# The shared expert's second layer cut into twelve pieces that run between the expert tiles, its gating moved to VectorE, and one PSUM bank for the turned tile

**Trace summary.** One profiled execution on the slowest core, in us unless ns is written; L12 is line 12 of the kernel. 1 busy time (PEld: TensorE's weight loads), 2 busy tenths in 40 slices (PEclk: granted clock), 3 DMA queues, 4 the chain that ended last, 5 costly groups with the idle time before them and its releaser, 6 DMA issues.

```text
span 1996.8 us, 46972 instructions
## 1 busy us (share of the span) xinstructions
PE 1707.8 (86%) x14448; PEld 1249.5 (63%) x14448; DVE 1845.8 (92%) x3074; ACT 1582.8 (79%) x4189; POOL 1575.9 (79%) x1286
## 2 busy tenths in 40 slices
PE   5888888888899888988899888988898889978984
PEld 3656665655666666665666666655666666655874
DVE  4899999998999999998899999997999999997665
ACT  5888888878888888878788888878888888864453
POOL 0899989986788888875788888885788888893574
PEclk8999999999999999989899999999999999998997
DMA  2000000000000000000000000000000000005113
GB/s 55 1 1 0 0 0 0 0 0 1 1 0 0 0 0 0 0 1 1 1 0 0 0 0 0 0 1 1 2 0 0 0 0 0 0 15 165 35 51 93
DMA packets 25810, 21.25 MB, mean 11 GB/s; under 512 B 6166, under 2 KB 22316, under 8 KB 25740
## 3 DMA queue, kind: packets, MB, share of 16 engines
q1 hardware_dynamic: 22988, 14.74, 2.5%
q0 software_dynamic: 2752, 5.64, 1.1%
HBM read 15.46 MB, written 4.92 MB: 10 GB/s over the span
## 4 chain that ended last, share of the span: by engine, by line
PE 31%; DVE 14%; ACT 11%; POOL 11%; issue 8%; DVEq 1%; DMA 1%; POOLq 0%; SPq 0%; ACTq 0%
PE ups L1464 12%; POOL gring L401 7%; DVE hring L961 7%; PE yps L1441 5%; PE mm L1404 4%; ACT U L484 4%; DVE hring L971 3%; ACT nrm L560 2%; ACT decay L542 2%; PE mm L1396 2%; POOL y_rows L454 1%; POOL U L447 1%; PE ups L1470 1%; ACT nmr L557 1%; DVE xD L855 1%
## 5 line engine op out<-in xcount | busy, mean ns | idle before, releaser
L401 POOL TENSOR_TENSOR gring<-hring,crep 128x1024 f32<-128x1024 f32 x576 | 1364.3, 2369 | 230.0 <-DVE hring L971 146.7
L484 ACT ACTIVATE U<-v,Bn 128x256 f32<-128x256 f32 x2176 | 896.6, 499 | 0.0
L961 DVE TENSOR_TENSOR_SCAN hring<-decay,hcar,ups 128x512 f32<-128x512 f32 x663 | 793.7, 1259 | 14.1 <-PE ups L1464 14.1
L1464 PE MATMUL ups<-ident,U 128*128 128x128 f32 x4608 | 729.4, 284 | 18.5 <-ACT U L484 7.0
L1464 PEld LDWEIGHTS ups<-ident,U 128*128 128x128 f32 x4608 | 551.7, 150 | 229.2 <-issue 152.3
L971 DVE TENSOR_TENSOR_SCAN hring<-decay,hcar,ups 128x256 f32<-128x256 f32 x978 | 663.2, 729 | 31.2 <-ACT decay L542 15.9
L1441 PE MATMUL yps<-gring,sel 128*32 128x256 f32 x4608 | 371.4, 394 | 117.2 <-POOL gring L401 114.5
L1441 PEld LDWEIGHTS yps<-gring,sel 128*32 128x32 f32 x4608 | 91.3, 108 | 219.9 <-POOL gring L401 176.5
L1404 PE MATMUL mm<-imix,yT 128*128 128x256 f32 x544 | 129.0, 380 | 0.0
L1470 PEld LDWEIGHTS ups<-ident,hcaT 72*128 72x128 f32 x816 | 125.6, 194 | 0.0
L1470 PE MATMUL ups<-ident,hcaT 72*128 (+1 forms) x816 | 116.0, 211 | 0.0
(11 more groups left out here) (256 smaller groups left out, 2082.9 us busy)
## 6 DMA issues: line engine op xcount, KB each, us to landing
decay<-in_We SPq DMA_DIRECT2D x12, 384.0 KB, 7.0
decay<-in_We SPq DMA_DIRECT2D x12, 192.0 KB, 6.8
gring<-y_rows SPq DMA_DIRECT2D x8, 256.0 KB, 5.0
xmid<-in_hidden SPq DMA_DIRECT2D x8, 128.0 KB, 3.3
h_rows<-U SPq DMA_DIRECT2D x4, 256.0 KB, 3.2
out<-xmid SPq DMA_DIRECT2D x8, 128.0 KB, 1.9
U<-h_rows,nx POOLq DMA_INDIRECT x43, 2.8
y_rows<-U,nx POOLq DMA_INDIRECT x43, 2.3
```

Of the source, the lines that this page charges most:

```text
L401: nc.gpsimd.tensor_tensor(gring[:, g % 4, :, :], hring[:, g % 4, :, :], crep[:, b, q:q + 1, :].to_broadcast([128, 4, T]), ALU.mult).then_i ...
L484: last = A(U[:, q, tt, :, 32 * n:32 * n + 32], v[:, b, tt, :].rearrange("p (k d) -> p k d", k=8), ACT.Copy, scale=Bn[:, b, tt, 4 * q + n:4 ...
L961: V.tensor_tensor_scan(hring[:, g % 4, 2 * k:2 * k + 2, :].rearrange("p j t -> p (j t)"), decay[:, tile // 2, b, :, :].rearrange("p j t -> ...
L1464: last = MM(ups[:, bank, at:at + 128], U[:, q, tt, 4 * blk + j, :], ident[:, :], start=True, stop=not state, is_transpose=True, skip_group ...
```

**Old kernel.**

| | before |
|---|---|
| median of three runs | 1996.68 us |
| profiled execution, its own time | 1998.6 us |
| its span in the trace | 1996.8 us |
| busy: TensorE, VectorE, ScalarE, GpSimd | 1707.8, 1845.8, 1582.8, 1575.9 us |
| list of rows ready, first gather issued | 1848.84 us |
| seventh gather issued | 1857.50 us |
| idle of GpSimd between it and the first scatter, ended by the copy of tile 0's result | 11.3 us |
| one turn of a tile on TensorE | 0.11 us |
| last scatter issued | 1973.75 us |

**Reference program.**

```python
def _L0_ffn_ref(x, Ws1, bs1, Ws2, bs2, We1, be1, We2, be2, Wr, br):
    D = 128; E = 12; HS = 2 * D; HR = 3 * D; TAU = 1.5
    def _geglu(h):
        a, g = jnp.split(h, 2, axis=-1)
        return a * jax.nn.gelu(g, approximate=False)
    xf = x.reshape(-1, Dm)                      # 2048 tokens
    ys = _geglu(xf @ Ws1 + bs1) @ Ws2 + bs2     # shared expert
    logits = (xf @ Wr + br) / TAU
    top_val, top_idx = jax.lax.top_k(logits, 2)
    top_w = jax.nn.softmax(top_val, axis=-1)
    onehot = jax.nn.one_hot(top_idx, E, dtype=x.dtype)
    w = jnp.einsum('nke,nk->ne', onehot, top_w)
    h = jnp.einsum('nd,edh->enh', xf, We1) + be1[:, None, :]
    act = _geglu(h)
    yE = jnp.einsum('enh,ehd->end', act, We2) + be2[:, None, :]
    yr = jnp.einsum('end,ne->nd', yE, w)
    return (ys + yr).reshape(B, T, Dm)
```

**Patch.** Of the four second layers of the shared expert only the first stays ahead of the tiles. The other three are cut in four pieces each, one for every 128 tokens, and issued after the second layer of tiles 1, 4, 7, ... 34, into the second bank of `yps`. That bank was one of two into which gathered tiles were turned in alternation; now all are turned in bank 0, so that a turn waits for the copy of the tile before. The copies out (`shared_y`) and the additions to the residual (`base`) follow at tiles 10, 22 and 34. The gating of the first four halves moves from GpSimd to VectorE: one in the wait for the rank matmuls, two in the wait for the list of rows, one behind it. The GELU outputs of the first six halves get buffers of their own, so that ScalarE does not wait for the gating, and the sixth first layer moves ahead of the matmuls that form the list.

```diff
--- before.py
+++ after.py
@@ -42,6 +42,7 @@
 NSH = 2 * NC
 AHEAD = 6
 NSP = 4
+PIECES = tuple(range(1, 37, 3))
 RING = 8
 
 
@@ -261,6 +262,7 @@
         we = gflat[:, 0:3 * EW].rearrange("p (s f) -> p s f", s=3)
         ysh = (v[:, 0, :, :], v[:, 1, :, :], xD[:, 0, :, :], xD[:, 1, :, :])
         gel = xT[:, :, :]
+        gelu_of = tuple(y.rearrange("p u w -> p (u w)") for y in ysh) + 2 * (gel[:, 0, :], gel[:, 1, :])
         xTs = gy[:, :, :].rearrange("p k t -> p (k t)")[:, 0:3 * 128].rearrange("p (s t) -> p s t", s=3)
         actw = xm[:, :, :].rearrange("p k w -> p (k w)")[:, 0:3 * HR].rearrange("p (s k t) -> p s k t", s=3, k=3)
         rows = delta[:, :, :].rearrange("p k d -> p (k d)")[:, 0:6 * DM].rearrange("p (k b d) -> p k b d", k=3, b=NB)
@@ -435,10 +437,6 @@
                     x = slice(c * NTT + b * NT, c * NTT + (b + 1) * NT)
                     pool.wait_ge(h_mod, c * NB + b + 1)
                     G(hm[:, x, :], hm[:, x, :], each(rows[:, 1, b, :], NT), ALU.add).then_inc(h_row, 1)
-
-            for n in range(NSP):
-                pool.wait_ge(s_gelu, 2 * n + 2)
-                G(shg[n // 2][:, n % 2, :], shg[n // 2][:, n % 2, :], gel[:, n % 2, :], ALU.mult).then_inc(s_act, 1)
 
             def gather(j):
 
@@ -764,23 +762,23 @@
             def shared_gelu(n):
 
                 act.wait_ge(s_mm, n + 1)
-                if n >= 2:
+                if n >= NSP + 2:
                     act.wait_ge(s_act, n - 1)
-                A(gel[:, n % 2, :], ups[:, 2 + n % 2, :], ACT.Gelu, bias=bs1s[:, 2 + n % 2:3 + n % 2]).then_inc(s_gelu, 1)
+                A(gelu_of[n], ups[:, 2 + n % 2, :], ACT.Gelu, bias=bs1s[:, 2 + n % 2:3 + n % 2]).then_inc(s_gelu, 1)
                 if n < NSP:
                     A(shg[n // 2][:, n % 2, :], ups[:, n % 2, :], ACT.Identity, bias=bs1s[:, n % 2:n % 2 + 1]).then_inc(s_gelu, 1)
 
             def shared_y(c):
 
                 act.wait_ge(s_dn, c + 1)
-                A(ysh[c][:, :, :].rearrange("p u w -> p (u w)"), mm[:, c % 2, :], ACT.Copy).then_inc(s_y, 1)
+                A(ysh[c][:, :, :].rearrange("p u w -> p (u w)"), (yps[:, 1, :] if c else mm[:, 0, :]), ACT.Copy).then_inc(s_y, 1)
 
             def x_tile(j):
 
                 act.wait_ge(t_T, j + 1)
                 if j >= 3:
                     act.wait_ge(t_a, j - 2)
-                A(xTs[:, j % 3, :], yps[:, j % 2, 0:128], ACT.Copy).then_inc(t_x, 1)
+                A(xTs[:, j % 3, :], yps[:, 0, 0:128], ACT.Copy).then_inc(t_x, 1)
 
             def gelus(j):
 
@@ -817,24 +815,23 @@
             weights_T(2)
             weights_T(3)
             shared_gelu(4)
+            shared_gelu(5)
             act.wait_ge(id_mm, 1)
             A(idsb, yps[0:NTL, 0, 0:128], ACT.Copy).then_inc(id_sb, 1)
-            shared_gelu(5)
             shared_y(0)
             shared_gelu(6)
             shared_gelu(7)
-            shared_y(1)
             x_tile(0)
             x_tile(1)
-            shared_y(2)
             gelus(0)
-            shared_y(3)
             for j in range(NTL):
                 if j + 2 < NTL:
                     x_tile(j + 2)
                 if j + 1 < NTL:
                     gelus(j + 1)
                 y_out(j)
+                if j in PIECES[3::NTT]:
+                    shared_y(1 + PIECES.index(j) // NTT)
             for c in range(NC):
                 act.wait_ge(y_in[c], 32)
                 for k in range(NTT):
@@ -1235,9 +1232,13 @@
 
             def shared_act(n):
 
+                if n < NSP:
+                    dve.wait_ge(s_gelu, 2 * n + 2)
+                    V.tensor_tensor(shg[n // 2][:, n % 2, :], shg[n // 2][:, n % 2, :], gelu_of[n], ALU.mult).then_inc(s_act, 1)
+                    return
                 dve.wait_ge(s_gelu, NSP + n + 1)
-                dve.wait_ge(s_act, NSP)
-                V.scalar_tensor_tensor(shg[n // 2][:, n % 2, :], ups[:, n % 2, :], bs1s[:, n % 2:n % 2 + 1], gel[:, n % 2, :],
+                dve.wait_ge(h_row, NC * NB)
+                V.scalar_tensor_tensor(shg[n // 2][:, n % 2, :], ups[:, n % 2, :], bs1s[:, n % 2:n % 2 + 1], gelu_of[n],
                                        ALU.add, ALU.mult).then_inc(s_act, 1)
 
             dve.wait_ge(r_e, 1)
@@ -1255,6 +1256,7 @@
             V.tensor_tensor(wt[:, :, 0:NE], wt[:, :, 0:NE], wtb, ALU.add).then_inc(r_w, 1)
 
 
+            shared_act(0)
             dve.wait_ge(r_rank, 1)
             counts = mm[:, 1, NE * NRT:NE * NRT + NE]
             V.tensor_tensor(over, counts.rearrange("p (e o) -> p e o", o=1).to_broadcast([128, NE, 16]),
@@ -1301,7 +1303,8 @@
             dve.wait_ge(own, 2)
             V.tensor_scalar(eid.bitcast(U32), eidf, NE - 1.0, None, ALU.min).then_inc(own, 1)
 
-            shared_act(4)
+            shared_act(1)
+            shared_act(2)
             dve.wait_ge(id_T, 1)
             V.tensor_scalar(rowu.bitcast(U32), yps[:, 1, 0:NTL], 0.25, None, ALU.add).then_inc(r_id, 1)
             dve.wait_ge(r_id, 1)
@@ -1313,7 +1316,7 @@
             dve.wait_ge(r_id, 4)
             V.tensor_scalar(hidx.bitcast(U32), tok, 0.0, None, ALU.max).then_inc(r_id, 1)
 
-            for n in range(5, NSH):
+            for n in range(3, NSH):
                 shared_act(n)
 
             def base(c):
@@ -1352,8 +1355,10 @@
                 last.then_inc(t_act, 1)
                 if j + 2 < NTL:
                     weights(j + 2)
-                if j in (6, 9, 12, 15):
-                    base((j - 6) // 3)
+                if j == 6:
+                    base(0)
+                if j in PIECES[3::NTT]:
+                    base(1 + PIECES.index(j) // NTT)
 
             dve.wait_ge(s_base, NC)
             for c in range(NC):
@@ -1738,21 +1743,24 @@
                 MM(ups[:, k, :], ws1[:, 128 * k:128 * k + 128], hTf[:, c, :], start=True, stop=True)
                 MM(ups[:, 2 + k, :], ws1[:, HS + 128 * k:HS + 128 * k + 128], hTf[:, c, :], start=True, stop=True).then_inc(s_mm, 1)
 
-            def shared_down(c):
-
-                pe.wait_ge(s_act, 2 * c + 2)
-                if c < 2:
-                    pe.wait_ge(w_Ts, NC)
-                else:
-                    pe.wait_ge(s_y, c - 1)
-                for x in range(NTT):
-                    MM(mm[:, c % 2, 128 * x:128 * x + 128], wTs[c][:, 128 * x:128 * x + 128], be2s[:, :], start=(x == 0), stop=False,
+            def shared_down(c, *xs):
+
+                o = yps[:, 1, :] if c else mm[:, 0, :]
+                if 0 in xs:
+                    pe.wait_ge(s_act, 2 * c + 2)
+                    if c < 2:
+                        pe.wait_ge(w_Ts, NC)
+                    else:
+                        pe.wait_ge(s_y, c)
+                for x in xs:
+                    MM(o[:, 128 * x:128 * x + 128], wTs[c][:, 128 * x:128 * x + 128], be2s[:, :], start=(x == 0), stop=False,
                        skip_group_check=True)
-                for x in range(NTT):
+                for x in xs:
                     for k in range(2):
-                        last = MM(mm[:, c % 2, 128 * x:128 * x + 128], shg[c][:, k, 128 * x:128 * x + 128], ws2[:, k, :],
+                        last = MM(o[:, 128 * x:128 * x + 128], shg[c][:, k, 128 * x:128 * x + 128], ws2[:, k, :],
                                   start=False, stop=(k == 1), skip_group_check=True)
-                last.then_inc(s_dn, 1)
+                if NTT - 1 in xs:
+                    last.then_inc(s_dn, 1)
 
             pe.wait_ge(f_con, 16 * 3)
             shared_up(0)
@@ -1783,6 +1791,7 @@
             weights_T(2)
             weights_T(3)
             shared_up(4)
+            shared_up(5)
             for m in range(NASG):
                 if m % 8 == 0:
                     pe.wait_ge(r_lo, m // 8 + 1)
@@ -1791,16 +1800,15 @@
             last.then_inc(id_mm, 1)
             pe.wait_ge(id_sb, 1)
             TR(yps[:, 1, 0:NTL], idsb, ident[0:NTL, 0:NTL]).then_inc(id_T, 1)
-            shared_up(5)
 
             def turn(j):
 
                 pe.wait_ge(got[j % RING], 16 * (j // RING + 1))
-                if j >= 2:
-                    pe.wait_ge(t_x, j - 1)
+                if j:
+                    pe.wait_ge(t_x, j)
                 else:
                     pe.wait_ge(r_id, 1)
-                TR(yps[:, j % 2, 0:128], xg[:, j % RING, :], ident[:, :]).then_inc(t_T, 1)
+                TR(yps[:, 0, 0:128], xg[:, j % RING, :], ident[:, :]).then_inc(t_T, 1)
 
             def up(j):
 
@@ -1825,28 +1833,27 @@
                 pe.wait_ge(t_wd, j + 1)
                 if j >= 2:
                     pe.wait_ge(t_y, j - 1)
-                else:
-                    pe.wait_ge(s_y, NC - 1 + j)
+                elif j == 0:
+                    pe.wait_ge(s_y, 1)
                 for k in range(3):
                     last = MM(mm[:, j % 2, 0:128], actw[:, j % 3, k, :],
                               we[:, j % 3, 2 * HR + 128 * k:2 * HR + 128 * k + 128], start=(k == 0), stop=(k == 2))
                 last.then_inc(t_dn, 1)
 
```

(7 more changed lines are left out.)

**Forecast.** GpSimd was taken to pace the tiles at about 2.57 us each, so the first scatter sets the end; it comes 9.3 us sooner, the rest moves along unchanged and pieces cost nothing: 1987.4 us, range 1984.5 to 1991.0.

**After the run.** Change in run time: -0.43%.

The changed kernel takes 1988.37 us (median of six runs, 1987.96 to 1989.94), the kernel before beside it 1996.33 us (1995.77 to 1997.08). The ratio is 0.9957 with a 95% interval of 0.9946 to 0.9968: faster by 0.43%, 8.0 us by the medians. Timed again, it came out at 1989.58 against 1996.81 us, ratio 0.9956 (0.9942 to 0.9970).

What follows compares the result with a forecast made beforehand.

Steps and rivals of the forecast that it cites:

- The main cause: Prologue ahead of the first scatter: three of four shared second layers, 3.06 us each, leave TensorE, 9.2 us in all.
- GpSimd paces the tiles: Tile loop: gather and scatter issues on GpSimd cost about 2.57 us a tile, so the first scatter sets the end.
- the last two first layers and the copies of the weights: Start of tiles: layers 6 and 7 and the first weights' copies bound it, first matmuls at about 1855.3 instead of 1861.69.
- The shorter ranking: Ranking ahead of the tiles: without GpSimd's gating the first comparison shortens from 2.30 us, but TensorE gives back only about 0.7.
- The start: Ahead of the loop: first scatter at about 1859.5 us instead of 1868.8, 9.3 us sooner, later scatters moving along unchanged.
- No charge for the pieces: Tile loop: twelve pieces of 0.77 us, one every third tile, leave TensorE at 2.38 us, under 2.57, costing nothing.
- One bank for the turn: Tile loop: each turn waits for the previous tile's copy, which should be done, as it stands a tile earlier on ScalarE.
- The feared slowdown to 2.9 us a tile: Tile loop: bank wait and pieces add 0.33 us a tile, 13.9 us against 9.3, giving 2001 us; chance of slower 0.03.

**Why the prediction was right.**

The forecast was 1987.4 us, in a range of 1984.5 to 1991.0; measured were 1988.37 us, 8.0 less than before, at a ratio of 0.9957 (0.9946 to 0.9968).

**The main cause.** Three of the shared expert's four second layers, 3.06 us each on TensorE, no longer stand between the list of rows and the first scatter. With the three put back whole, and everything else as changed, the kernel took 1992.85 us, ratio 0.9988 (0.9977 to 0.9998). That takes back 4.7 us of the gain by the medians and 6.2 by the ratios, of 8.0 and 8.6. In the trace the first scatter then goes 45.7 us after the first shared matmul, against 36.3 changed and 46.5 before (1.6 us of the 45.7 belong to a stretch of TensorE at half its clock).

**GpSimd paces the tiles: right.** The forecast took a tile to cost the time of one gather and one scatter issue on GpSimd, so that an earlier first scatter moves the whole loop. The 36 tiles between the first scatter and the one behind the last gather take 97.4 us before and 97.0 and 97.3 in two traces of the changed kernel. With the moved pieces left out altogether they still take 97.3. That is 2.7 us a tile, not the 2.57 of the forecast, which does not matter, as it is the same on both sides. Part of it is VectorE's doing: the timeline of the changed kernel shows an issue beside the copies of the first tile's weights, behind four of 0.94 to 0.96 us with no copy beside them.

```profile
1852.25 0.94 POOL L445 DMA_INDIRECT U<-h_rows,nx  x1 [0.30 <-issue]
...
1853.14 0.56 DVE L1339 COPY gring<-decay 128x768 f32 x1 [0.33 <-issue]
1853.50 1.21 POOL L445 DMA_INDIRECT U<-h_rows,nx  x1 [0.30 <-issue]
1853.62 0.36 DVE L1340 COPY gring<-decay 128x390 f32 x1
```

The Trainium skill, page "SBUF — State Buffer", section "SBUF: two separate sides", says that while VectorE runs an fp32 copy from SBUF to SBUF, GpSimd is locked out of a port that the two share and cannot write its DMA descriptors. The rows agree, 1.21 against 0.94 us.

**Where the time of the start went.** From the first shared matmul to the first scatter, 10.26 us fell away. TensorE is through with the list of rows 1.77 us sooner (at 1844.80 us, 22.89 behind that matmul, instead of 1846.93, 24.66 behind). Behind that point it has 3 x 3.06 + 1.91 = 11.09 us less to do, the 1.91 being the sixth first layer, but the first scatter comes only 8.49 us sooner from there. Of the 2.60 us between the two, 2.05 are waits, for the copy of the first turned tile and for the first tile's weights (timeline of the changed kernel; the wait stands in brackets):

```profile
1852.34 0.30 PE L1811 MATMUL yps<-ident,U 128*128 128x128 f32 x1 [0.93 <-ACT gy L781]
...
1853.76 1.60 PE L1823 MATMUL ups<-gy,gring 128*128 128x128 f32 x12 [1.12 <-DVE gring L1339]
```

The second of them decides: the chain of waits runs from the eighth first layer over ScalarE and VectorE to the copy of those weights. The forecast had said that the last two first layers and the copies of the weights would bound the start, and that is right.

**The shorter ranking: right in kind, mis-sized.** The forecast gave it 0.7 us, on the reasoning that TensorE would be the one to wait for. It is 1.45 us at the first gather. The forecast looked at one slowed operation, a comparison of 2.30 instead of 1.21 us; three are shorter in the changed kernel, 0.17, 0.88 and 1.22 us instead of 1.18, 1.97 and 2.30. With the gating back on GpSimd the first gather returns to the very time it had before (26.57 us after the first shared matmul, 25.12 changed), and the first of the three, on 12 elements, takes 1.18 us again. The Trainium skill, page "SBUF — State Buffer", section "Who interferes with whom", has the rule that a VectorE instruction with two inputs in SBUF contends with a GpSimd instruction that reads SBUF; this trace agrees. The forecast was right that the sixth first layer takes some of this back: behind the list instead of ahead of it, the list is ready another 1.2 us sooner, but the first scatter goes 0.7 us later, and the time stays the same (1989.62 against 1989.58 us).

**The start: forecast 9.3 us sooner, found 10.3.** The first tile was expected at 1855.3 us and came at 1853.76. Of these 1.5 us 0.75 are the list, which came that much sooner than reckoned, and 0.36 the scan, which ended sooner in this trace. The first scatter was expected at 1859.5 and came at 1858.19.

**No charge for the pieces: the step that missed.** The forecast had a piece at 0.77 us, a twelfth of the three layers, and TensorE at 2.38 us a tile, with slack to spare. Each of the twelve pieces takes 1.05 us (chain of waits of the changed kernel, one of them):

```profile
1891.71 0.41 PE yps L1756 x2
1892.12 0.64 PE yps L1760 x4
```

In groups of two and four, the same matmuls take 0.21 and 0.16 us each, and in the whole layer, in groups of eight and sixteen, 0.14 and 0.12. Three tiles with one piece take 7.41 us, from 1891.71 to 1899.12, which is 2.47 us a tile. The forecast also left out that an addition to the residual holds VectorE, and TensorE behind it, by up to 1.6 us; 5.6 us of waits for VectorE stand in the trace, four of the five behind an addition. From the first piece to the last TensorE then takes 2.60 us a tile, almost level with GpSimd's 2.7. The loop keeps its pace, but from the first scatter to the last the four traces with pieces take 107.0 to 107.2 us and the four without 105.4 to 106.6. With the pieces left out, the last scatter goes 0.7 us sooner and the ratio is 0.9953 (0.9937 to 0.9968) instead of 0.9957.

**One bank for the turn: right.** Alone it leaves the time where it was, ratio 1.0002 (0.9992 to 1.0013). It costs one wait of 0.8 us at the second turn, which the forecast overlooked, and none in the loop. The feared slowdown to 2.9 us a tile did not come.

**How near the number is, and luck.** In the traces the stage from the first shared matmul to the end is 9.4 to 10.4 us shorter, more than the 9.3 of the forecast; the times are 7 to 8 us shorter, less than that. That the forecast stands within 1 us of the measured time is in part luck: the larger gain at the start, the uncharged pieces, and this difference work against each other.

**Open.** What makes the difference between the 9.4 to 10.4 us of the traces and the 7 to 8 us of the times is not shown. The scan ahead ended anywhere between 1818.7 and 1823.9 us in eight traces of the same code, and two of them have a stretch at half the clock; either can mislead in one trace, but no run isolates it.

**What to carry to other kernels.**

Where one engine issues at a fixed pace per tile, the time is set by its first issue: look at what stands between the data being ready and that issue, and move it into the gaps of the engines that are faster than the pace. Add up those gaps with everything that goes into them, the copies and additions that follow the moved work too, and price a piece by itself: cut to pieces, the moved work took 12.6 us instead of 9.2. And a chain of waits that runs over an engine does not prove that it sets the pace when two engines are nearly level: with 12.6 us of its work taken out, the last scatter came 0.7 us sooner, and the time fell by 0.8 us by the ratios and 2 by the medians, within the noise.

**What the runs showed of the hardware.**

The granted clock of TensorE can fall to half for a few microseconds in one run at a place where other runs have none; it did so in two of eight traces. With the gating back on GpSimd it fell in the middle of the first tiles, after two short waits of 0.9 and 1.2 us (windows, with the columns of the first line):

```profile
core 0: us, PE busy (x) PEld busy (x) DVE busy (x) ACT busy (x) POOL busy (x), PEclk, DMA share, GB/s
1855.00:1856.00 1.00, 1.00 (x10) 1.00 (x10) 0.42 (x2) 0.64 (x3) 0.95 (x1) 0.86 0.34 74
1856.00:1857.00 1.00, 1.00 (x7) 1.00 (x6) 0.63 (x3) 0.52 (x2) 0.00 (x0) 0.50 0.25 57
```

The changed kernel has nearly the same waits, 0.9 and 1.1 us, at the same place, and its clock stayed at 1.00. In the kernel with the three layers put back it fell after a wait of 0.8 us; the kernel before with one bank alone has that wait too and stayed at 1.00. 0.50 is the lower of the two levels, 1.2 GHz. It cost 1.3 us there (twelve matmuls in 2.77 instead of 1.50 us) and 1.6 us in the kernel with the three layers put back (sixteen in 3.61 instead of 1.98). A difference of 1 to 2 us between two single traces can therefore be the clock's, and the durations of equal matmuls tell whether it is.
